# Image tokens normalised with features on the partitions, in one block with the attention

## The chip, the cores and the metric

One core of a Trainium2 chip runs the kernel. The metric is device time in microseconds (us); lower is better. Before the change it is 809.72 us, the median of three runs (809.3 to 811.62).

## The reference

Sixteen images (3x96x96) are cut into 36 patches each, projected to 128 features and normalised; the tokens go ahead of 128 text tokens, which makes 164 tokens an image. Then comes one block of attention (8 heads, the 25 largest scores of each row kept), and a mixture of experts (64 experts, six a token, two shared). Cut to what the change touches:

```python
main = proj(x, W_main, b_main)
xl = proj(_shift2d(x, 0, -SHIFT), W_sx, b_sx)
xr = proj(_shift2d(x, 0, SHIFT), W_sx, b_sx)
yu = proj(_shift2d(x, -SHIFT, 0), W_sy, b_sy)
yd = proj(_shift2d(x, SHIFT, 0), W_sy, b_sy)
tok = jnp.concatenate([main, xl, xr, yu, yd], axis=-1)
mu = jnp.mean(tok, axis=-1, keepdims=True)
var = jnp.mean(jnp.square(tok - mu), axis=-1, keepdims=True)
tok = (tok - mu) * jax.lax.rsqrt(var + EPS) * ln_g + ln_b
...
h = jnp.concatenate([tok, txt], axis=1)
h = h + attention(_layernorm(h))   # q, k, v; top 25 of 164 scores; softmax over those
h = h + ffn(_layernorm(h))         # 64 experts, six a token, two shared
```

## The kernel before

The kernel runs in four stages, each in a block of its own: `prologue` (image tokens), `attention` (with the router of the experts), `experts` and `combine`.

`prologue`. TensorE multiplies the patches (768 values, in six chunks of 128) by `w_all`, as 14 and then 2 images of 36 columns (line 221). ScalarE copies the result into `grid`, an 8x8 frame with a zero border for each image. Five products with the matrices of `perm`, each with the grid shifted by one place, put each feature's half patches together (line 229). ScalarE adds the bias; then TensorE transposes each image to tokens on 36 partitions (line 235), and VectorE does the layer norm on those: statistics, subtract and multiply (line 273), gain and shift (277, 280), and once more the statistics for the attention's own layer norm (284 to 296). The attention's block starts when the prologue's has ended on all engines.

`attention`. Images go in pairs, eight of them. For a pair, ScalarE normalises the text and the patches (672, 674), TensorE transposes them into `x_T` (features on partitions, 164 columns an image) and multiplies by the weights of q, k and v. POOL spreads q over the heads with a mask (`spread`, 862). The 2 x 1312 rows of scores are 21 tiles, in seven groups of three (`GROUPS`). For each group G: TensorE makes the scores two groups ahead, ScalarE copies them out of PSUM (731), VectorE finds the 25 largest by four rounds of maximum and replacement (940 to 979), ScalarE sums the kept ones and takes the exponentials of all (736 to 752), POOL masks them (877), TensorE transposes them (511, 512), ScalarE copies the transposes (761), and TensorE multiplies by v (`attend`).

The order is written by hand: on each engine `body(i, first, last)` goes over the seven groups of pair i, and each engine does the steps of several groups in a fixed order. ScalarE's round g sums group g-1, copies the transposes of g-2 and the scores of g+2:

```python
if not (first and g == 0):
    sum_kept((g - 1) % GROUPS, G - 1)
if not (first and g < 2):
    take_pt(i if g >= 2 else i - 1, (g - 2) % GROUPS, G - 2)
if not (first and g == 0):
    mark_kept((g - 1) % GROUPS, G - 1)
    exp_all((g - 1) % GROUPS, G - 1)
if g + 2 < GROUPS:
    copy_scores(i, g + 2, G + 2)
```

VectorE's group G waits for the copied scores and for POOL's mask product of group G-3 (four slots of buffers). `loop` unrolls the first three pairs and the last, and loops over the others. From the third pair on the router of the pair two before is done between the groups, and POOL scatters its tokens to `dispatch` in HBM.

SP issues, at the start of the attention's block, the router's constants, the six pieces of `w_gu` (expert weights), the zeros of `dispatch` and `w_d` of the shared experts; it waits for the end of the attention before `w_d` of the others.

## Time and profile before

| what | value |
|---|---|
| median of three runs | 809.72 us |
| the profiled execution | 812.85 us |
| its span | 811.0 us |
| busy: VectorE / POOL / TensorE / ScalarE | 606.7 / 504.1 / 502.2 / 440.5 us |
| instructions | 16783 |

The span is what the profiler recorded of the execution; 1.85 us lie around it. All times in the rows are from the span's start. A busy share is an average over the stages: the prologue (to 41 us), attention (to about 445 us), the tail of the router (to about 500 us), experts and combining.

### The profile page before, as it was taken

The page shows a single profiled execution, that of the slowest core. Times are in us where ns is not written, and L with a number is a line of the kernel's source. Part 1 is how long each engine was busy: PE and PEld are TensorE (multiplying, and loading weights), DVE is VectorE, ACT ScalarE, POOL GpSimd, SP SyncE. Part 2 cuts the span into 40 slices and gives each one's busy share as a digit, 9 for nine tenths or more (in the row PEclk, how much of TensorE's full clock was granted, in tenths as well). Part 3 has the DMA queues.
Part 4 walks back from the last instruction along what each step waited for, and adds up shares of the span by engine and source line. Part 5 has one row for each costly group of instructions (what it writes and reads, how often), then busy time and mean ns, then how long its engine had stood idle before and what let it go on. Part 6 is the DMA issues. An engine that isn't in the chain of part 4 may idle for free. (4 is left out here: it accounts for less than half of the span.)

```text
span 811.0 us, 16783 instructions
## 1 busy us (share of the span) xinstructions
PE 502.2 (62%) x3126; PEld 405.9 (50%) x3127; DVE 606.7 (75%) x3138; ACT 440.5 (54%) x1464; POOL 504.1 (62%) x628
## 2 busy tenths in 40 slices
PE   6054667676655757556465646577777776876172
PEld 3044455555544535445443334576767666775051
DVE  2939999999999998999997334466757656656088
ACT  1046877878777787778685430345544544544010
POOL 1033323468788686887868677177777777777353
PEclk9566567756777767678865558799998999999597
DMA  5089900001010010100101172344444444443195
GB/s 193 0 325 258 184 2 1 1 21 36 23 45 31 20 42 14 46 29 20 43 24 52 47 260 66 96 133 119 140 130 131 139 120 130 130 130 91 38 286 167
DMA packets 59243, 76.23 MB, mean 94 GB/s; under 512 B 11417, under 2 KB 48802, under 8 KB 58306
## 3 DMA queue, kind: packets, MB, share of 16 engines
...
q10 hardware_dynamic: 4802, 2.06, 1.0%
q8 instruction: 12, 0.20, 0.1%
...
## 5 line engine op out<-in xcount | busy, mean ns | idle before, releaser
L1493 POOL DMA_INDIRECT results<-y,dest x186 | 180.0, 968 | 73.8 <-issue 47.0
L511 PE MATMUL b_pt<-ident,e_all 128*82 128x128 f32 x168 | 61.3, 376 | 141.5 <-POOL e_all L877 141.5
L1184 POOL DMA_INDIRECT dispatch<-rec,rows_i x126 | 123.4, 979 | 38.7 <-issue 37.2
L1520 PE MATMUL b_gu<-xT,w_now 128*128 128x128 f32 x744 | 107.3, 291 | 14.3 <-DVE w_now L1608 13.8
L1570 ACT ACTIVATE y<-b_y,rec 128x128 f32<-128x128 f32 x186 | 58.5, 368 | 99.2 <-PE b_y L1530 72.3
L511 PEld LDWEIGHTS b_pt<-ident,e_all 128*82 128x82 f32 x168 | 26.9, 160 | 165.1 <-issue 157.9
L1520 PEld LDWEIGHTS b_gu<-xT,w_now 128*128 128x128 f32 x744 | 98.3, 206 | 16.8 <-issue 12.2
L967 DVE MATCH_REPLACE8 work<-top,work 128x164 f32<-128x164 f32 x336 | 101.7, 312 | 0.0
L877 POOL TENSOR_TENSOR e_all<-e_all,work 128x492 f32<-128x492 f32 x56 | 68.9, 1231 | 39.0 <-ACT e_all L752 38.3
L1624 DVE SCALAR_TENSOR_TENSOR chosen<-rec,before 128x64 f32<-128x64 f32 x186 | 40.5, 228 | 68.0 <-issue 45.0
L1530 PE MATMUL b_y<-w_d,hid 128*128 x372 | 65.5, 301 | 36.5 <-DVE hid L1613 26.6
L958 DVE MAX8 top<-work 128x8 f32<-128x164 f32 x336 | 87.3, 314 | 0.0
L1530 PEld LDWEIGHTS b_y<-w_d,hid 128*128 128x128 f32 x372 | 52.3, 203 | 46.4 <-issue 45.5
L761 ACT ACTIVATE w_d<-b_pt 82x768 f32<-82x768 f32 x56 | 44.7, 798 | 55.5 <-PE b_pt L512 55.5
L1608 DVE COPY w_now<-w_gu 128x256 f32 x186 | 58.2, 315 | 10.3 <-issue 5.9
L512 PE MATMUL b_pt<-ident,e_all 128*82 128x128 f32 x168 | 61.6, 377 | 0.0
L752 ACT ACTIVATE e_all<-scores,shift 128x164 f32<-128x164 f32 x168 | 59.6, 419 | 1.5 <-POOL shift L870 1.1
L940 DVE MAX8 top<-scores 128x8 f32<-128x164 f32 x168 | 43.8, 316 | 18.3 <-ACT scores L731 16.3
L739 ACT ACTIVATE kept<-top,neg_max 128x25 f32<-128x25 f32 x168 | 51.1, 306 | 1.8
L979 DVE MATCH_REPLACE8 work<-top,work 128x164 f32<-128x164 f32 x168 | 51.5, 312 | 0.0
L952 DVE MATCH_REPLACE8 work<-top,scores 128x164 f32<-128x164 f32 x168 | 50.9, 312 | 0.0
L1511 PE MATMUL b_xT<-ident,rec 128*128 128x128 f32 x186 | 38.5, 291 | 16.4 <-DMA rec<-dispatch 16.2
...
## 6 DMA issues: line engine op xcount, KB each, us to landing
...
patches<-in_patches SPq DMA_DIRECT2D x6, 288.0 KB, 6.2
```

The costliest lines, as they stand in the source:

```text
L511: pe.transpose(b_pt[0:HK, 0, t, :], pr[:, 0:HK], ident[:, :])
L512: last = pe.transpose(b_pt[0:HK, 1, t, :], pr[:, HK:L], ident[:, :])
L752: act.activation(e_all[:, slot(g), t, :], scores[:, slot(g), t, :], ACT.Exp, bias=shift[:, slot(g), t:t + 1]).then_inc(ea_ready, 1)
L877: po.tensor_tensor(e_all[:, slot(g), :, :], e_all[:, slot(g), :, :], work[:, slot(g), :, :], ALU.mult).then_inc(p_ready, 1)
L958: seen[t] = link(ve.max(top[:, s, t, 8 * rnd:8 * rnd + 8], work[:, s, t, :]))
L967: seen[t] = link(ve.match_replace(work[:, s, t, :], top[:, s, t, 8 * rnd:8 * rnd + 8], work[:, s, t, :], MARK))
L1184: po.indirect_dma_start(self.dispatch, bass.IndirectOffsetOnAxis(rows[0:m, t, k:k + 1], 0), rec[0:m, t, :], None).then_inc(sent, 16)
L1493: po.indirect_dma_start(results, bass.IndirectOffsetOnAxis(dest[:, j, t:t + 1], 0), y[:, j, t, :], None).then_inc(stored[j], 16)
L1520: last = pe.matmul(b_gu[j % 3][:, half, t, :], w_now[:, j % 3, t, half * D:(half + 1) * D], xT[:, j, t, :], start=True, stop=True)
L1530: last = pe.matmul(b_y[j % 3][:, t, :], hid[:, j, t, :], w_d[:, bass.ds(e[t], 1), :].rearrange("p a n -> p (a n)"), start=True, stop=True)
L1570: act.activation(y[:, j, t, :], b_y[j % 3][:, t, :], ACT.Copy, scale=rec[:, j, t, bass.ds(D + e[t], 1)]).then_inc(y_ready, 1)
L1608: ve.tensor_copy(w_now[:, j % 3, t, :], w_gu[:, bass.ds(e[t], 1), :].rearrange("p a n -> p (a n)")).then_inc(w_ready, 1)
```

## The change

The prologue's block goes; its work is a class `Tokens` whose methods are called inside the attention's block. Everything stays with features on the partitions: the matrices of `perm` are multiplied on the host by I - 1/128, so the five products give centred features; a sixth matrix centres the bias. ScalarE squares, a product with `avg` (1/128 everywhere) gives each column's variance on all partitions, and rstd is Exp(-0.5 Ln(var + eps)). The second layer norm is done the same way, from the product with `cg` (centring and gain). Its result is written to `x_T` or kept in `xp`, with no transpose; POOL's `patches(n)` copies a pair's 72 columns from `xp`. `h2_patch` gets the residual rows by eight transposes in the second pair.

The images go in two waves (`WAVES`): four ahead of the first scores (144 columns), twelve (432 columns) inside the groups of the first pair, the last of it in the second. The buffers lie in `w_gu`, so SP issues the expert weights only when they are free. `dispatch` is zeroed at the start, after POOL's clearings. VectorE takes the statistics of four texts first and of the other twelve before its first maximum, and spreads half of the first image's q; ScalarE no longer normalises patches in each pair, TensorE no longer transposes them, and one product adds a pair's patch residual in place of two. Weights q, k, v, o and the identity come as one array, `mats`, the columns of constants as `cols`.

```diff
+WAVES = ((0, 4), (4, B))
+WAVE = tuple((hi - lo) * NP_ for lo, hi in WAVES)
+COLS = tuple(slice(lo * NP_, hi * NP_) for lo, hi in WAVES)
...
+        flat = v["w_gu"][:, :, :].rearrange("p n d -> p (n d)")
...
+    def project(self, pe, w, bank, lo, hi):
+        for c in range(lo, hi):
+            if w == 0 and c % 3 == 0:
+                pe.wait_ge(self.w_in[c // 3], 16)
+                pe.wait_ge(self.p_in[c // 3], 16)
+            if w == 1 and c == 0:
+                pe.wait_ge(self.p_in[2], 16)
+            last = pe.matmul(bank[:, 0:WAVE[w]], self.w_all[:, c, :], self.patches[w][:, c, :],
+                             start=(c == 0), stop=(c == CHUNKS - 1))
+        if hi == CHUNKS:
+            last.then_inc(self.proj_done, 1)
+
+    def centre_bias(self, pe, bank):
+        pe.wait_ge(self.perm_in, 16)
+        pe.wait_ge(self.cols_in, 16)
+        pe.matmul(bank[:, 0:2], self.perm[:, 5, :], self.b_tok, start=True, stop=True).then_inc(self.cb_done, 1)
...
+    def shift(self, pe, w, bank):
+        lo, hi = WAVES[w]
+        pe.wait_ge(self.grid_ready, w + 1)
+        for s, (di, dj) in enumerate(((0, 0), (0, 1), (0, -1), (1, 0), (-1, 0))):
+            last = pe.matmul(bank[:, 0:WAVE[w]].rearrange("p (b i j) -> p b i j", i=6, j=6),
+                             self.perm[:, s, :], self.grid[:, lo:hi, 1 + di:7 + di, 1 + dj:7 + dj],
+                             start=(s == 0), stop=(s == 4))
+        last.then_inc(self.sum_done, 1)
...
+    def variance(self, pe, w, bank):
+        pe.wait_ge(self.sq_ready, 2 * w + 1)
+        if w == 0:
+            pe.wait_ge(self.cg_ready, 1)
+        pe.matmul(bank[:, 0:WAVE[w]], self.avg, self.sq[:, COLS[w]], start=True, stop=True).then_inc(self.var_done, 1)
...
+    def gained(self, pe, w, bank):
+        pe.wait_ge(self.c_ready, w + 1)
+        if w == 0:
+            pe.wait_ge(self.cg_ready, 2)
+        pe.matmul(bank[:, 0:WAVE[w]], self.cg, self.c[:, COLS[w]], start=True, stop=True).then_inc(self.m_done, 1)
...
+    def centre(self, act, w, bank):
+        if w == 0:
+            act.wait_ge(self.cb_ready, 1)
+        act.wait_ge(self.sum_done, w + 1)
+        act.activation(self.sq[:, COLS[w]], bank[:, 0:WAVE[w]], ACT.Square, bias=self.cb[:, 0:1]).then_inc(self.sq_ready, 1)
+        act.activation(self.c[:, COLS[w]], bank[:, 0:WAVE[w]], ACT.Identity, bias=self.cb[:, 0:1]).then_inc(self.c_ready, 1)
+
+    def scale(self, act, w, bank):
+        act.wait_ge(self.var_done, 2 * w + 1)
+        act.activation(self.lr[:, COLS[w]], bank[:, 0:WAVE[w]], ACT.Ln, bias=self.eps).then_inc(self.lr_ready, 1)
+        act.wait_ge(self.lr_ready, 2 * w + 1)
+        act.activation(self.r[:, COLS[w]], self.lr[:, COLS[w]], ACT.Exp, scale=-0.5).then_inc(self.r_ready, 1)
...
+    def gains(self, po):
+        po.memset(self.avg, 1.0 / D).then_inc(self.cg_ready, 1)
+        po.wait_ge(self.perm_in, 16)
+        po.wait_ge(self.cols_in, 16)
+        po.tensor_scalar(self.cg, self.perm[:, 5, :], self.gain, None, ALU.mult).then_inc(self.cg_ready, 1)
+
+    def scaled(self, po):
+        po.wait_ge(self.m_ready, 1)
+        po.wait_ge(self.r_ready, 3)
+        po.tensor_tensor(self.t[:, COLS[1]], self.m[:, COLS[1]], self.r[:, COLS[1]], ALU.mult).then_inc(self.t_ready, 1)
...
+    def normal(self, po, w):
+        po.wait_ge(self.c_ready, w + 1)
+        po.wait_ge(self.r_ready, 2 * w + 1)
+        po.tensor_tensor(self.xh[:, COLS[w]], self.c[:, COLS[w]], self.r[:, COLS[w]], ALU.mult).then_inc(self.xh1_ready, 1)
...
+                for half in range(2):
+                    lo, hi = 3 * half, 3 * half + 3
+                    sp.dma_start(tok.patches[0][:, lo:hi, :], a["patches_a"][:, lo:hi, :]).then_inc(tok.p_in[half], 16)
+                sp.dma_start(h_text[:, 0:4, :], a["txt"][:, 0:4, :]).then_inc(t_in[0], 16)
+                sp.dma_start(mats[:, 0:3, :], a["mats"][:, 0:3, :]).then_inc(m_in, 16)
+                sp.dma_start(h_text[:, 4:B, :], a["txt"][:, 4:B, :]).then_inc(t_in[1], 16)
+                sp.dma_start(tok.patches[1][:, :, :], a["patches_b"]).then_inc(tok.p_in[2], 16)
+                sp.dma_start(mats[:, 3:5, :], a["mats"][:, 3:5, :]).then_inc(r_in, 16)
+                sp.dma_start(rows[:, :], a["rows"]).then_inc(r_in, 16)
...
-                for lo in range(0, NE + NS, 11):
-                    sp.dma_start(v["w_gu"][:, lo:lo + 11, :], a["w_gu"][:, lo:lo + 11, :]).then_inc(v["weights_in"], 16)
-
+                sp.wait_ge(zeroed, 4)
                 sp.dma_start(v["dispatch"].rearrange("(e r) c -> r e c", e=NE)[0:P, :, :],
                              v["zeros"][:, :].rearrange("p (a c) -> p a c", a=1).broadcast_to([P, NE, REC])).then_inc(zeros_out, 16)
                 sp.dma_start(v["w_d"][:, NE:NE + NS, :], a["w_d"][:, NE:NE + NS, :]).then_inc(v["shared_in"], 16)
                 for t, n in ((regions, "region_all"), (names, "names"), (tile_no, "tile_no"),
                              (spare, "spare"), (part_no, "part_no")):
                     sp.dma_start(t[:, :], a[n]).then_inc(c_in, 16)
+                sp.wait_ge(tok.hp_ready, 2)
+                sp.wait_ge(tok.x_ready, 2)
+                sp.wait_ge(tok.var_done, 4)
+                for lo in range(0, NE + NS, 11):
+                    sp.dma_start(v["w_gu"][:, lo:lo + 11, :], a["w_gu"][:, lo:lo + 11, :]).then_inc(v["weights_in"], 16)
...
                 def project_q(n):
                     pe.wait_ge(xT_ready, n + 1)
+                    pe.sem_inc(marker, 1)
+                    pe.wait_ge(xP_ready, n + 1)
...
+                        if first and g < 2:
+                            tok.project(pe, 1, b_scores[2], 3 * g, 3 * g + 3)
+                        if g == 1 and isinstance(i, int) and i == 1:
+                            pe.wait_ge(tok.r_ready, 4)
+                            tok.turn(pe, 0, b_q)
...
+                        if g == 2 and first:
+                            pe.wait_ge(xT_ready, 2)
+                            tok.shift(pe, 1, b_x)
+                        if g == 2 and isinstance(i, int) and i == 1:
+                            pe.wait_ge(tok.hp_ready, 1)
+                            tok.turn(pe, 1, b_q)
...
+                        if g == 4 and first:
+                            pe.wait_ge(q_ready, 2)
+                            tok.variance(pe, 1, b_q)
+                            tok.gained(pe, 1, b_x)
...
+                        if g == 6 and first:
+                            pe.wait_ge(tok.r_ready, 3)
+                            tok.variance2(pe, 1, b_q)
+
+                tok.project(pe, 0, b_scores[0], 0, CHUNKS)
+                tok.centre_bias(pe, b_q)
+                tok.shift(pe, 0, b_scores[1])
+                tok.variance(pe, 0, b_scores[2])
+                tok.gained(pe, 0, b_scores[0])
+                pe.wait_ge(m_in, 16)
                 transposes(0)
+                tok.variance2(pe, 0, b_scores[1])
+                pe.wait_ge(tok.cb_ready, 1)
...
+                        if first and g == 1:
+                            deviation(1)
+                            tok.tokens(act, 0)
+                        if first and g == 2:
+                            tok.take_grid(act, 1, b_scores[2])
+                        if first and g == 3:
+                            tok.centre(act, 1, b_x)
+                        if first and g == 5:
+                            tok.scale(act, 1, b_q)
+                            tok.take_m(act, b_x)
+                        if first and g == 6:
+                            tok.square2(act, 1)
+                        if isinstance(i, int) and i == 1:
+                            if g == 0:
+                                tok.scale2(act, 1, b_q)
+                                tok.tokens(act, 1)
+                            if g == 2:
+                                tok.take_turned(act, 0, b_q)
...
+                tok.take_grid(act, 0, b_scores[0])
+                tok.take_bias(act, b_q)
+                act.wait_ge(tok.cols_in, 16)
+                deviation(0)
+                tok.centre(act, 0, b_scores[1])
+                tok.scale(act, 0, b_scores[2])
                 take_xT(0)
+                tok.square2(act, 0)
+                tok.scale2(act, 0, b_scores[1])
...
+                tok.gains(po)
+                for t, value in ((v["v_all"], 0.0), (v["zeros"], 0.0), (v["ones_sq"], 1.0)):
+                    po.memset(t.ap(), value).then_inc(zeroed, 1)
                 po.memset(top[:, :, :, :], MARK).then_inc(zeroed, 1)
+                router.constants(po)
...
+                def patches(n):
+                    po.wait_ge(v_done, n)
+                    if isinstance(n, int) and n < 3:
+                        po.sem_inc(marker, 1)
+                        po.wait_ge(tok.x_ready, 1 if n == 1 else 2)
+                    src = tok.xp[:, n * T2:(n + 1) * T2] if isinstance(n, int) else tok.xp[:, bass.ds(n * T2, T2)]
+                    po.tensor_copy(x_T[:, :, 0:NP_], src.rearrange("p (u t) -> p u t", u=2)).then_inc(xP_ready, 1)
...
+                        if g == 0 and isinstance(i, int) and i == 1:
+                            tok.inputs(po)
+                        if g == 1 and not last:
+                            patches(i + 1)
+                        if first and g == 0:
+                            po.wait_ge(mv_ready, 2)
+                            po.tensor_scalar(nbias_t[:, 4:B], mv_t[:, 4:B, 0], -1.0, None, ALU.mult).then_inc(neg_ready, 1)
+                        if first and g == 2:
+                            po.wait_ge(rstd_ready, 2)
+                            po.sem_inc(marker, 1)
+                            po.wait_ge(neg_ready, 1)
+                            po.tensor_tensor(nbias_t[:, 4:B], nbias_t[:, 4:B], rstd_t[:, 4:B], ALU.mult).then_inc(nb_ready, 1)
+                        if first and g == 5:
+                            tok.scaled(po)
+                            tok.biased(po)
+                        if first and g == 6:
+                            tok.normal(po, 1)
+
+                po.wait_ge(zeroed, 4)
+                po.wait_ge(router.set0, 11)
+                tok.normal(po, 0)
...
+                moments(0)
+                ve.wait_ge(rstd_ready, 1)
+                ve.wait_ge(mv_ready, 1)
+                ve.scalar_tensor_tensor(out=nbias_t[:, 0:4], in0=mv_t[:, 0:4, 0], scalar=-1.0, in1=rstd_t[:, 0:4],
+                                        op0=ALU.mult, op1=ALU.mult).then_inc(nb_ready, 1)
+                ve.wait_ge(nb_ready, 1)
+                for u in range(2):
+                    ve.tensor_scalar(xh_t[:, u, :], h_text[:, u, :], rstd_t[:, u:u + 1], nbias_t[:, u:u + 1],
+                                     ALU.mult, ALU.add).then_inc(xh_ready, 1)
+                tok.first_inputs(ve, b_scores[0], x_T, xP_ready)
+                ve.wait_ge(q_ready, 1)
+                ve.tensor_tensor(q_exp[:, 0, 0:H // 2, :],
+                                 q_T[:, 0, :].rearrange("p (a l) -> p a l", a=1).broadcast_to([P, H // 2, L]),
+                                 head_mask[:, 0:H // 2].rearrange("p (h a) -> p h a", a=1).broadcast_to([P, H // 2, L]),
+                                 ALU.mult).then_inc(qe_first, 1)
+                moments(1)
```

VectorE ahead of its first maximum, before, from the first statistics of the image tokens on. `ps_tok` and `h_patch` are those tokens on 36 partitions, `mv_p` and `sd_p` their mean, variance and deviation:

```order
L263 BN_STATS stats_p<-ps_tok 36x6 x16
L266 BN_AGGR mv_p<-stats_p 36x2 x16
L268 TENSOR_SCALAR mv_p<-mv_p 36x16
L270 RECIPROCAL sd_p<-sd_p 36x16
L273 TENSOR_SCALAR h_patch<-ps_tok,mv_p,sd_p 36x128 x16
L277 TENSOR_TENSOR h_patch<-h_patch,gain 36x2048
L280 TENSOR_TENSOR h_patch<-h_patch,shiftb 36x2048
L284 BN_STATS stats_p<-h_patch 36x6 x16
L287 BN_AGGR mv_p<-stats_p 36x2 x16
L289 TENSOR_SCALAR mv_p<-mv_p 36x16
L291 RECIPROCAL rstd_t<-sd_t 128x16
L293 RECIPROCAL rstd_p<-sd_p 36x16
```

The same place now. `w_gu` stands for the new buffers that lie in it:

```order
L1130 BN_STATS stats_t<-h_text 128x6 x4
L1133 BN_AGGR mv_t<-stats_t 128x2 x4
L1142 SCALAR_TENSOR_TENSOR nbias_t<-mv_t,rstd_t 128x4
L1146 TENSOR_SCALAR xh_t<-h_text,rstd_t,nbias_t 128x128 x2
L291 TENSOR_TENSOR w_gu<-b_scores,w_gu 128x144
L295 SCALAR_TENSOR_TENSOR x_T<-w_gu,cb 128x2x36
L295 SCALAR_TENSOR_TENSOR xp<-w_gu,cb 128x72
L1150 TENSOR_TENSOR w_d<-q_T,cols 128x656
L1130 BN_STATS stats_t<-h_text 128x6 x12
```

What dealt with 16 images of patches is now three instructions over at most 144 columns and half a spread of q (`w_d<-q_T,cols`); the statistics of twelve texts stand after that.

TensorE in rounds 0 and 1 of the first pair, before, behind the scores of groups 0 to 2. `b_v<-wv,x_T` makes v, `b_x` takes the transposes of the next pair, lines 494 to 501 are the scores of group 3, and 511 the first transpose of probabilities:

```order
L470 MATMUL b_v<-wv,x_T 82x128 x4
L454 MATMUL b_x<-ident,xh_p 128x36
L455 MATMUL b_x<-ident,xh_t 128x128
L454 MATMUL b_x<-ident,xh_p 128x36
L455 MATMUL b_x<-ident,xh_t 128x128
L494 MATMUL b_scores<-k_T,w_d 128x164
L496 MATMUL b_scores<-k_T,w_d 128x164
L497 MATMUL b_scores<-k_T,w_d 32x164
L501 MATMUL b_scores<-k_T,w_d 128x164
L511 MATMUL b_pt<-ident,e_all 82x128
```

The same place now:

```order
L495 MATMUL b_v<-mats,x_T 82x128 x4
L478 MATMUL b_x<-mats,xh_t 128x128 x2
L168 MATMUL b_scores<-w_gu 128x432 x3
L525 MATMUL b_scores<-k_T,w_d 128x164
L527 MATMUL b_scores<-k_T,w_d 128x164
L528 MATMUL b_scores<-k_T,w_d 32x164
L532 MATMUL b_scores<-k_T,w_d 128x164
L168 MATMUL b_scores<-w_gu 128x432 x3
L542 MATMUL b_pt<-mats,e_all 82x128
L543 MATMUL b_pt<-mats,e_all 82x128
```

Two pieces of three products over 432 columns (the second wave's projection) stand around the scores of group 3, ahead of the first probability transposes; the transposes of the patches are gone.

## Rows read from the trace of the kernel before

**Rows 1.** The page: totals of each engine (us, share, instructions).
```profile
PE 502.2 (62%) x3126; PEld 405.9 (50%) x3127; DVE 606.7 (75%) x3138; ACT 440.5 (54%) x1464; POOL 504.1 (62%) x628
```

**Rows 2.** Windows: busy us per engine, granted TensorE clock, DMA share, GB/s.
```profile
20.00:40.00 20.00, 2.06 (x19) 1.62 (x18) 18.61 (x81) 0.67 (x4) 0.00 (x0) 0.60 0.00 0
...
80.00:100.00 20.00, 12.87 (x74) 9.73 (x74) 19.55 (x112) 15.95 (x56) 7.27 (x8) 0.59 1.11 197
...
560.00:811.00 251.00, 160.84 (x1140) 142.50 (x1138) 155.78 (x629) 98.36 (x310) 170.80 (x189) 0.89 0.47 135
```

**Rows 3.** VectorE's waits, 54 to 445 us: total us, times, longest.
```profile
DVE top L940 <- ACT scores L731: 16.3, 5, 12.8
DVE rows_f L1319 <- PE b_q L1258: 8.6, 5, 2.2
```

**Rows 4.** Timeline, 0 to 85 us: start, duration, engine, line, instruction [idle before].
```profile
0.71 0.95 POOL L169 MEMSET v_all<- 82x1024 f32 x1 [0.29 <-POOLq L1845]
...
3.62 0.12 POOL L1152 MEMSET rows_f<- 128x24 f32 x1
...
6.30 8.67 PE L221 MATMUL ps_u<-patches,w_all 128*128 128x504 f32 x24 [6.30 <-DMA patches<-in_patches]
...
8.12 0.33 PEld L221 LDWEIGHTS ps_u<-patches,w_all 128*128 128x128 f32 x1 [0.51 <-issue]
8.96 0.33 PEld L221 LDWEIGHTS ps_u<-patches,w_all 128*128 128x128 f32 x1 [0.51 <-issue]
...
10.98 0.19 PEld L221 LDWEIGHTS ps_u<-patches,w_all 128*128 128x128 f32 x1 [0.23 <-issue]
11.40 0.19 PEld L221 LDWEIGHTS ps_u<-patches,w_all 128*128 128x128 f32 x1 [0.23 <-issue]
...
13.51 3.19 DVE L254 BATCH_NORM_STATS2 stats_t<-h_text 128x6 f32<-128x128 f32 x16 [11.47 <-DMA h_text<-in_txt]
...
16.73 1.17 DVE L257 BATCH_NORM_AGGREGATE mv_t<-stats_t 128x2 f32<-128x6 f32 x16
...
31.29 2.28 DVE L277 TENSOR_TENSOR h_patch<-h_patch,gain 36x2048 f32<-36x2048 f32 x1
...
41.83 0.98 POOL L849 MEMSET top<- 128x1056 f32 x1 [38.10 <-POOLq L164]
...
46.80 1.46 PE L460 MATMUL b_q<-x_T,wq 128*128 128x328 f32 x2 [0.53 <-ACT x_T L681]
...
48.30 0.53 ACT L687 ACTIVATE q_T<-b_q,bq 128x328 f32<-128x328 f32 x1 [1.55 <-PE b_q L460]
48.91 4.71 POOL L862 TENSOR_TENSOR w_d<-q_T,head_mask 128x1312 f32<-128x1312 f32 x2 [5.50 <-ACT q_T L687]
...
54.17 0.79 DVE L940 MAX8 top<-scores 128x8 f32<-128x164 f32 x3 [12.84 <-ACT scores L731]
```

**Rows 5.** DMA, 0 to 60 us: GB/s in 40 slices; issue, KB, us to landing.
```profile
GB/s 0 140 328 412 395 364 410 405 161 0 0 0 0 0 0 5 0 0 0 0 0 0 0 0 0 0 0 0 51 79 212 406 413 406 443 413 443 421 428 451
...
patches<-in_patches SPq DMA_DIRECT2D x6, 288.0 KB, 6.2
...
w_all<-in_w_all SPq DMA_DIRECT2D x1, 384.0 KB, 3.9
```

**Rows 6.** Timeline of ScalarE in the first pair, 57 to 112 us.
```profile
73.37 0.21 ACT L736 ACTIVATE neg_max<-top 128x3 f32<-128x3 f32 x1 [1.50 <-DVE work L979]
...
77.11 0.58 ACT L731 ACTIVATE scores<-b_scores 128x492 f32<-128x492 f32 x1
...
79.73 0.21 ACT L736 ACTIVATE neg_max<-top 128x3 f32<-128x3 f32 x1 [1.62 <-DVE work L979]
...
83.94 0.39 ACT L694 ACTIVATE k_T<-b_v,bk 128x164 f32<-128x164 f32 x1
```

**Rows 7.** The same of TensorE and of POOL.
```profile
66.27 1.85 PE L501 MATMUL b_scores<-k_T,w_d 128*128 128x164 f32 x6
...
77.09 1.23 POOL L877 TENSOR_TENSOR e_all<-e_all,work 128x492 f32<-128x492 f32 x1 [1.86 <-ACT e_all L752]
```

389 lines of the change are left out of this document (181 added, 208 removed).

## The prediction

> **What bounds the kernel now.** I read the page's totals, then the windows, then VectorE's waits, then the timeline of the first 60 us. The totals: of a span of 811.0 us VectorE is busy 606.7, the most of all engines [rows 1]. The windows show where that matters: from 80 to 100 us VectorE works 19.55 of 20 us, the others less; from 560 us on (experts and combining) no engine is full [rows 2]. So in the attention stretch VectorE's selection of the 25 largest scores sets the pace, and whatever delays its first maximum delays all that follows. The waits of the stretch 54 to 445 us say the same: 16.3 us for scores in five waits, 12.8 of them the one ahead of the first group [rows 3].
>
> The first maximum comes at 54.17 us [rows 4]. Until 41 us the prologue holds it: the text statistics are over at 17.9 (16.73+1.17), and then VectorE normalises 16 images with tokens on 36 partitions, two instructions over 2048 columns at 2.28 us each among them; from 20 to 40 us it is busy 18.61 us and nearly nothing else works [rows 2, 4]. From 46.80 us the chain to the first maximum is the usual one: q product 1.46, q copied 0.53, spread by POOL (two instructions in 4.71, 2.35 each), scores, copy, maximum.
>
> **What the change does to the start.** Only four images go ahead, with features on the partitions, and their statistics become products with a constant matrix, taken by ScalarE. I build the new chain from rows. TensorE's clock first: 128x504 weights follow at 0.84 us (8.12 to 8.96, the 1.2 GHz level) and later at 0.42 (10.98 to 11.40, 2.4 GHz), after 4 us of unbroken products [rows 4]. The new chain has pauses like the stretch from 46.80, so I take the lower level: 0.84/504 = 1.67 ns a column and pass, two passes a product; 144 columns make 0.48, with weights and end about 0.53. ScalarE: 164 columns take 0.39 and 492 take 0.58 [rows 6]; 144 make 0.38.
> - First halves of patches and weights: the old 384 KB landed 3.9 us after issue, and the old first product began at 6.30, behind those and a piece of 288 [rows 4, 5]. Now 408 KB stand ahead. I take 4.8, between 3.9 and 6.3.
> - Projection 6 x 0.53 = 3.2: 8.0. Grid copy 0.4: 8.4. Five shifted products 2.7: 11.1. Square 0.4: 11.5. Variance 0.75: 12.3. Ln and Exp 0.8: 13.1.
> - VectorE's first product 0.35: 13.5; square of it 0.7, as ScalarE first copies the text half: 14.2; variance again 0.75: 14.95; Ln and Exp 0.85: 15.8; the input to x_T 0.3: 16.1.
> - q product 1.46: 17.6. q copied 0.55: 18.2. VectorE spreads half of the first image itself: 656 elements at 2.28/2048 = 1.11 ns, 0.8: 19.0. On the score side 2.9 more (from POOL's first half done at 48.91 + 2.35 to the maximum at 54.17) gives 21.9; but VectorE also does the statistics of twelve texts there, 12 x 0.20 and 12 x 0.073 from 3.19 and 1.17 for 16 [rows 4], 3.4 with the waits: **22.4**.
>
> The table load stays one of the two before (it is under the DMAs), and the boundary between the blocks goes. POOL first waits for perm and cols: some 1.6 MB stand ahead of them on the two queues, moved by 7 us at the rates of [rows 5] (slices of 1.5 us), landed at perhaps 9. Then it does its clearings, 3.0 us from 0.71 to 3.74 and some 1.5 from 41.83 on in the old order [rows 4]: ready near 14 for a product that the Exp at 15.4 needs, 1 us of cover. If that cover fails, each microsecond counts. **Term 1: 54.17 - 22.4 = 31.8 us off.** Bounds: data at 3.9 and half of the 10.7 us of products at the upper level, 18.8; data at 6.3, POOL 1 us late, and 14 hand-overs dearer by 0.1 each, 26.3.
>
> **The second wave.** Twelve images, 432 columns, 0.72 us a pass and 1.44 a product at the lower level: 14 products, 20.2 us, half of that at the upper. They go between groups of the first pair, the first six around the scores of group 3. VectorE's groups last 6.36 us (79.73 - 73.37) [rows 6]. The cover: ScalarE copies scores at 77.11 to 77.69, POOL multiplies at 77.09 to 78.32 [rows 7], both in the round that begins at 73.37, and VectorE wants them two groups on, at 73.37 + 2 x 6.36 = 86.09: 8.4 and 7.8 us of room. ScalarE itself is idle 1.50 to 1.62 us a group [rows 6].
>
> I follow it cold, with rows: scores of three groups from 19.0 to 24.6 (a group is 1.85 [rows 7]), v and transposes 27.1, half A of the projection 31.4, scores of group 3, half B 37.6, so the probability transposes of group 0 end at 38.9 where ScalarE wanted them at 36.4. Its grid copy ends at 43.1; the shifted products, for which TensorE waits with the transposes of group 1 queued behind, at 50.3; ScalarE waits for those, POOL's product of group 2 ends at 55.2, and VectorE wanted it at 22.4 + 5 x 6.36 = 54.2. A stall of 1.0 us. ScalarE is 5 us behind then and makes it up in its idle share. Warm, there is none. **Term 2: +0.5**, between 0 and 1.0.
>
> The other additions cost nothing, and this covers them: ScalarE's ten instructions of 432 columns (0.6 each) and two of 512, at most three in a group, are under the room of 8 us; POOL has 3 us idle in each group of the first pair, and its four instructions of 432 columns take 1.1 each (1.23 for 492 [rows 7]). TensorE's waits for m, r and q come behind products that ScalarE finishes a group earlier; behind them stand scores two groups ahead. The first pair's last one, variance2, holds the scores of the next pair until ScalarE's round ends, 4 us of the 8. SP now holds the expert weights until the patch rows are turned, in the second pair, near 95 us; behind them only w_d of the routed experts waits, which wants the end of attention anyway, and the weights are there 300 us before their use. The zeros go out at 15 instead of 47 us: free. In each pair ScalarE and TensorE lose two small instructions each and POOL gains a copy of 0.3: nothing on VectorE. 0, with what is under rival 3.
>
> A rule against the change: POOL now does elementwise work. The row: 492 columns 1.23 us, 2.5 ns each, against VectorE's 1.11 [rows 4, 7]. The Trainium skill (GPSIMD Engine Reference, Performance versus the Vector engine) says to use VectorE for elementwise work, POOL being 1.96 times slower on one tensor_tensor. By that rule the four instructions would put 4 x 432 x 1.11 ns = 1.9 us on the engine that bounds, and the sum would come out at 780.3; by the rows they cost nothing where they are.
>
> **Sum**: 31.8 - 0.5 = 31.3 off the profiled execution, 812.85 to 781.55. The three timed runs have a median of 809.72, 3.1 below it; the same step gives **778.4 us**. Changes within 0.3% (2.4 us) can't be told from none.
>
> **Rivals.**
> 1. *The second wave shows.* Wholly exposed it costs 20.2 (TensorE), 7.4 (ScalarE), 4.4 (POOL), 1.7 (eight transposes) and 1 for hand-overs: 34.7 in place of term 2, or 812.6. For it: each engine waits in order, and groups of four engines hang on one product. Against: 8 us of room in each of eleven groups. A third exposed gives 789.5. Chance 0.10, 0.02 of it near no change.
> 2. *The start is longer*: DMA order (perm and cols behind four pieces) or POOL's clearings hold the chain, the first maximum at 27 to 30 us: 783 to 786. For it: no row shows two queues bringing these pieces, and the cover of the clearings is thin. Chance 0.07. Beside it: the Trainium skill (DMA: Bandwidth & Descriptors, Rules for kernel authors) wants 1 MiB or more a transfer, and these are 192 to 216 KB; interpolating its table (0.95 us for 64 KB, 6.15 for 1 MB) I estimate 6.8 us for four pieces one after the other, a microsecond behind my second halves, and the sum would be 779.5.
> 3. *More than the start.* VectorE waited 8.6 us for ranks in five pairs [rows 3], behind TensorE and ScalarE, which both lose work in each pair. Half to all of that gone: 774 to 770. Against: the rank waits hang on POOL's marks, too. Chance 0.08.
> 4. *Slower*: from 560 us on TensorE has 160.84 us of busy time at a granted 0.89 [rows 2]. Were the clock there the 0.59 of 80 to 100 us, the same products would take 242.6, 81.8 more. If all of that showed, the point from which the kernel is slower by 2.4 us is 33.7 more, a clock of 0.74. At 0.59, with half of the 90 us in which TensorE is idle there hiding some, 36.7 more: 815. Against: the stretch's own products and pauses are unchanged. Chance 0.03.
>
> **Numbers.** Forecast 0.72, its own bounds (start 18.8 to 26.3, stall 0 to 1.0) 774.3 to 782.8. Range 773.5 to 785.5: part of rivals 1 and 3 and all of 4 left out, under 0.2. Faster 0.95 (forecast, 2, 3, most of 1), same 0.02, slower 0.03 (4).
>
> **What would show it.** Right: VectorE's first maximum at 19 to 26 us, twelve text statistics directly before it; first-pair groups 6.4 us apart with at most one gap of about 1 us near group 5; the end of attention 31 us earlier and 440-us-on stretches of the old length; granted clock in the last 250 us 0.85 to 0.9. Wrong: a first maximum after 27 us (which engine's row is late names the term), gaps over 2 us ahead of several maxima in the first two pairs, with TensorE at the shifted products or ScalarE at transposes just before, or a last stretch of more than 253 us.

## The result and the profile after

The changed kernel takes 779.55 us (median of four runs, 778.54 to 780.28); the kernel before took 809.51 beside it (807.97 to 811.62). The ratio is 0.9629, with a 95% interval of 0.961 to 0.9648. The forecast was 778.4, in a range from 773.5 to 785.5.

The page's totals, which answer to [rows 1]:

```profile
span 777.5 us, 16676 instructions
...
PE 488.1 (63%) x3100; PEld 397.3 (51%) x3101; DVE 592.5 (76%) x3055; ACT 439.0 (56%) x1464; POOL 510.6 (66%) x644
```

VectorE lost 14.2 us of work and still leads. The windows that answer to [rows 2], in the same columns (the last stretch begins 30 us earlier, as the work does):

```profile
20.00:40.00 20.00, 15.11 (x63) 11.05 (x61) 19.11 (x110) 10.52 (x35) 6.33 (x7) 1.00 1.14 197
80.00:100.00 20.00, 14.88 (x99) 11.46 (x99) 16.75 (x95) 16.48 (x54) 5.55 (x8) 0.74 0.06 13
530.00:777.50 247.50, 160.55 (x1130) 142.87 (x1129) 155.40 (x624) 96.95 (x308) 168.70 (x187) 0.88 0.46 135
```

From 20 to 40 us, where VectorE used to normalise images alone, four engines now work on attention. The last stretch is what it was: 160.55 us of TensorE at 0.88 against 160.84 at 0.89. But from 80 to 100 us VectorE stands for 3.25 us, where it stood for 0.45 before. VectorE's waits from 24 to 413 us, the rows that answer to [rows 3], name them in the third line:

```profile
DVE rows_f L1488 <- PE b_q L1427: 6.6, 5, 1.8
DVE best L1448 <- ACT logits L1378: 4.3, 1, 4.3
DVE stats L1433 <- ACT h_patch L789: 3.2, 1, 3.2
```

The timeline of the first 26 us, to read against [rows 4]:

```profile
4.10 3.25 PE L168 MATMUL b_scores<-w_gu 128*128 128x144 f32 x12 [4.10 <-DMA w_gu<-in_w_all]
...
7.45 0.29 ACT L216 ACTIVATE w_gu<-b_scores 128x144 f32<-128x144 f32 x1 [3.56 <-PE b_scores L168]
...
9.67 0.56 PE L176 MATMUL b_q<-cols,w_gu 128*128 128x2 f32 x2 [2.33 <-DMA cols<-in_cols]
...
10.09 2.75 PE L182 MATMUL b_scores<-w_gu 128*128 128x144 f32 x10
...
11.17 3.81 DVE L1146 TENSOR_SCALAR xh_t<-h_text,rstd_t,nbias_t 128x128 f32<-128x128 f32 x2
...
14.26 0.57 POOL L958 MEMSET rec_b<- 128x579 f32 x1
...
15.09 0.31 DVE L291 TENSOR_TENSOR w_gu<-b_scores,w_gu 128x144 f32<-128x144 f32 x1
15.17 0.49 POOL L285 TENSOR_TENSOR w_gu<-w_gu 128x144 f32<-128x144 f32 x1 [0.33 <-ACT w_gu L234]
...
16.06 0.41 ACT L242 ACTIVATE w_gu<-w_gu,cb 128x144 f32<-128x144 f32 x1
...
16.52 0.85 PE L201 MATMUL b_scores<-w_gu 128*128 128x144 f32 x2 [0.77 <-ACT w_gu L242]
...
18.61 1.46 PE L485 MATMUL b_q<-x_T,mats 128*128 128x328 f32 x2 [1.24 <-DVE x_T L295]
...
21.43 2.41 DVE L1130 BATCH_NORM_STATS2 stats_t<-h_text 128x6 f32<-128x128 f32 x12
...
24.96 0.79 DVE L1076 MAX8 top<-scores 128x8 f32<-128x164 f32 x3 [0.18 <-DVE mv_t L1133]
```

There are two things to see. First, the projection ends at 7.35 us and ScalarE's copy of it at 7.74, but TensorE stands until `cols` is there and its next product begins at 9.67: 2.33 us of waiting, of which 1.9 lie behind the copy. Second, the last thing ahead of the first maximum is the statistics of twelve texts, as the prediction had it. The DMA issues of the first 12 us, against [rows 5]:

```profile
w_gu<-in_patches_a SPq DMA_DIRECT2D x2, 216.0 KB, 3.4
w_gu<-in_w_all ACTq DMA_DIRECT2D x2, 192.0 KB, 3.6
w_gu<-in_perm ACTq DMA_DIRECT2D x1, 384.0 KB, 7.4
...
cols<-in_cols ACTq DMA_DIRECT2D x1, 8.0 KB, 7.4
```

`cols` is 8 KB and needs 7.4 us; `perm`, issued at 1.64, needs as long and lands at about 9.0. The shifted products read `perm` themselves, so of the 1.9 us behind the copy some 1.3 belong to both pieces, and only the rest to `cols` alone.

The second wave, in TensorE, POOL and VectorE around groups 3 to 5 of the first pair; this answers to the groups of [rows 6, 7]:

```profile
28.20 2.34 PE L168 MATMUL b_scores<-w_gu 128*128 128x432 f32 x6
...
31.81 2.34 PE L168 MATMUL b_scores<-w_gu 128*128 128x432 f32 x6
...
43.23 6.11 PE L182 MATMUL b_x<-w_gu 128*128 128x432 f32 x10 [5.76 <-ACT w_gu L216]
44.05 0.78 DVE L1076 MAX8 top<-scores 128x8 f32<-128x164 f32 x3
...
50.40 0.79 DVE L1076 MAX8 top<-scores 128x8 f32<-128x164 f32 x3
52.38 1.23 POOL L993 TENSOR_TENSOR e_all<-e_all,work 128x492 f32<-128x492 f32 x1 [6.36 <-ACT e_all L823]
...
56.76 0.79 DVE L1076 MAX8 top<-scores 128x8 f32<-128x164 f32 x3
```

The maxima stay 6.35 to 6.36 us apart, and from the first pair's first maximum to the second pair's it is 45.05 us, as in the kernel before: in the first pair the wave is hidden. POOL's product of group 2 ends at 53.61 and VectorE wants it at 56.76.

Where the 33.5 us between the two spans (811.0 and 777.5) came from, by VectorE's first and last maximum of the attention:

| stretch | before | after | difference |
|---|---|---|---|
| start to first maximum | 54.17 | 24.96 | -29.2 |
| first to last maximum | 382.96 | 380.79 | -2.2 |
| last maximum to the end | 373.87 | 371.75 | -2.1 |

The medians differ by 30.0, not 33.5. The profiled execution of before took 812.85 us, 3.3 more than its median of 809.51, and that of after 779.31, close to its own. How the 3.3 us lie in the executions that were only timed, no trace shows. The -2.2 of the attention is itself a sum, of a second pair that is 1.9 longer and later pairs that are 4.1 shorter (more on both below). The -2.1 of the last stretch lies within what the same code varies by: from the last maximum to the end the changed kernel and its variants take 371.3 to 374.7 us.

### The profile page after: what moved, and what is told of

Read it like the earlier page. It is cut to its first block and busy times, and to the rows that moved or that the text cites. A ratio compares the mean times of both kernels' runs of the same rounds, so it can differ in the third digit from the quotient of the medians.

```text
span 777.5 us, 16676 instructions
## 1 busy us (share of the span) xinstructions
PE 488.1 (63%) x3100; PEld 397.3 (51%) x3101; DVE 592.5 (76%) x3055; ACT 439.0 (56%) x1464; POOL 510.6 (66%) x644
## 5 line engine op out<-in xcount | busy, mean ns | idle before, releaser
L542 PE MATMUL b_pt<-mats,e_all 128*82 128x128 f32 x168 | 57.2, 356 | 132.6 <-POOL e_all L993 132.6
L542 PEld LDWEIGHTS b_pt<-mats,e_all 128*82 128x82 f32 x168 | 25.4, 151 | 156.0 <-issue 152.3
L543 PE MATMUL b_pt<-mats,e_all 128*82 128x128 f32 x168 | 57.4, 357 | 0.0
L1680 PE MATMUL b_xT<-mats,rec 128*128 128x128 f32 x186 | 38.6, 292 | 18.2 <-DMA rec<-dispatch 17.8
L1724 ACT ACTIVATE xT<-b_xT 128x256 f32<-128x256 f32 x93 | 36.3, 390 | 22.4 <-PE b_xT L1680 19.2
## 6 DMA issues: line engine op xcount, KB each, us to landing
w_gu<-in_w_gu SPq DMA_DIRECT2D x6, 1408.0 KB, 14.2
```

The source lines that it names most:

```text
L542: pe.transpose(b_pt[0:HK, 0, t, :], pr[:, 0:HK], ident[:, :])
L543: last = pe.transpose(b_pt[0:HK, 1, t, :], pr[:, HK:L], ident[:, :])
```

## The experiments

The table has what each trace shows: first maximum, last maximum, the stretch between, the largest distance between two maxima in the second pair, and the median and ratio to before of each kernel's timed runs.

| kernel | first | last | between | distance | median | ratio (95%) |
|---|---|---|---|---|---|---|
| before | 54.17 | 437.13 | 382.96 | 8.56 | 809.51 | |
| after | 24.96 | 405.75 | 380.79 | 10.48 | 779.55 | 0.9629 (0.961-0.9648) |
| c0 | 24.77 | 405.09 | 380.32 | 10.04 | 779.8 | 0.963 (0.9604-0.9657) |
| c1 | 25.06 | 405.52 | 380.46 | 10.15 | 779.36 | 0.9616 (0.959-0.9642) |
| e1 | 23.00 | 403.33 | 380.33 | 10.04 | 777.26 | 0.9583 (0.9548-0.9618) |
| e2 | 24.80 | 403.00 | 378.20 | 7.14 | 777.75 | 0.9599 (0.9568-0.963) |
| e3 | 24.60 | 402.73 | 378.13 | 7.13 | 776.4 | 0.9586 (0.9556-0.9615) |
| e4 | 25.27 | 401.39 | 376.12 | 7.13 | 778.7 | 0.965 (0.9608-0.9692) |
| e5 | 24.81 | 405.14 | 380.33 | 8.19 | 780.13 | 0.9634 (0.9613-0.9655) |
| e6 | 41.93 | 418.96 | 377.03 | 7.13 | 794.56 | 0.9821 (0.9802-0.9839) |
| e7 | 22.20 | 401.29 | 379.09 | 7.88 | 775.95 | 0.957 (0.9547-0.9594) |
| e8 | 25.68 | 403.52 | 377.84 | 7.14 | 781.64 | 0.965 (0.9625-0.9676) |
| e9 | 20.01 | 400.39 | 380.38 | 10.08 | 774.69 | 0.9574 (0.9542-0.9606) |
| e10 | 22.51 | 400.69 | 378.18 | 7.14 | 776.21 | 0.959 (0.9568-0.9611) |

Two runs are the changed kernel again, c0 on the chip of e1 to e3 and c1 on that of e8 to e10.

> The changed kernel once more, as the measure for the runs beside it. Both theories: the ratio to the kernel before near 0.963, first maximum near 25.0 us, group 5 of the second pair 10.5 us after group 4.

> The changed kernel again, as the measure for the three beside it. First maximum 24.7 to 25.0 us, gap ahead of group 5 of the second pair 10.0 to 10.5, ratio near 0.963.

Both came back as after: 779.8 and 779.36, first maximum at 24.77 and 25.06. The kernels e4 to e7 ran on a third chip, without the changed kernel beside them; each ratio is to the kernel before on the same chip. Single runs of one kernel spread over 5.4 us in c1 (775.5 to 780.9) and over 9.6 in e4 (776.11 to 785.67), so the traces' stretches say more than the medians where a microsecond or two is at stake.

**e1: the late `perm` and `cols`.** SP holds the large loads back until `perm` and `cols` have landed.

```diff
+                sp.wait_ge(tok.perm_in, 16)
+                sp.wait_ge(tok.cols_in, 16)
                 sp.dma_start(h_text[:, 4:B, :], a["txt"][:, 4:B, :]).then_inc(t_in[1], 16)
```

> SP holds the twelve later texts, the later patches and the weights behind the arrival of perm and cols. Theory (TensorE stands still from 7.35 to 9.67 us because perm and cols share the queues with those large loads): perm and cols land near 7.5, the bias product starts there, the first maximum comes 1.5 to 2.2 us earlier, near 23.0, and the time falls by as much. Rival (perm and cols come last on ScalarE's queue and are late by their own size and latency): they land at 9.3 or later, the first maximum stays within 0.5 us of 25.0. Second rival: the later texts now land too late for the twelve statistics at 21.4 us, and the first maximum moves back behind them.

From e1's timeline:

```profile
7.96 0.35 PE L176 MATMUL b_q<-cols,w_gu 128*128 128x2 f32 x2
...
8.30 1.49 PE L182 MATMUL b_scores<-w_gu 128*128 128x144 f32 x10
...
9.26 4.01 DVE L1148 TENSOR_SCALAR xh_t<-h_text,rstd_t,nbias_t 128x128 f32<-128x128 f32 x2
...
12.55 0.57 POOL L960 MEMSET rec_b<- 128x579 f32 x1
...
13.20 0.29 DVE L291 TENSOR_TENSOR w_gu<-b_scores,w_gu 128x144 f32<-128x144 f32 x1
```

Both pieces need 5.7 us here instead of 7.4. TensorE no longer waits for them, and the shifted products begin 1.79 us earlier and run at 0.149 us a pass instead of 0.275. So the products end at 9.79, 3.05 us earlier. The first maximum comes only 1.96 earlier, and the last one 2.42. Against c0, on the same chip, it is 1.77 and 1.76. What took part of it back stands in the third row: VectorE normalises texts for 4.01 us, and its next product, which the chain wants, begins at 13.20, although ScalarE had delivered at 11.61. The first maximum is where it was expected, near 23.0. The wait for `perm` and `cols` is shown to be on the path, and what is late next with it; e1 releases the two together and does not tell which of them was worth how much.

**e3: POOL's clearings.** They run ahead of the product that makes `cg`, for which POOL waits for `perm` and `cols`, and no longer behind it.

```diff
-                tok.gains(po)
                 for t, value in ((v["v_all"], 0.0), (v["zeros"], 0.0), (v["ones_sq"], 1.0)):
...
                 po.memset(rec_b[:, :, :], 0.0).then_inc(set0, 1)
+                tok.gains(po)
```

> POOL does its clearings ahead of its wait for perm and cols, not behind it. Theory (VectorE's two products for xh_t took 3.81 us because POOL cleared buffers at the same time, and neither is on the path): they fall under 0.6 us, POOL's first product is ready at the same time, and the first maximum and the time stay within 0.3 us. Rival 1: the text half is on the path, and the first maximum comes earlier by 0.5 us or more. Rival 2: the zeros of dispatch go out at 8 us and not at 12.5 and hold up the loads: first maximum later.

The timeline of e3:

```profile
10.34 2.75 PE L182 MATMUL b_scores<-w_gu 128*128 128x144 f32 x10
...
11.43 0.60 DVE L1146 TENSOR_SCALAR xh_t<-h_text,rstd_t,nbias_t 128x128 f32<-128x128 f32 x2
...
15.34 0.31 DVE L291 TENSOR_TENSOR w_gu<-b_scores,w_gu 128x144 f32<-128x144 f32 x1 [3.31 <-ACT w_gu L234]
...
15.69 0.41 ACT L242 ACTIVATE w_gu<-w_gu,cb 128x144 f32<-128x144 f32 x1
```

The two instructions on the texts fall from 3.81 to 0.60 us with nothing changed but the time of the clearings. VectorE's product stands 5.00 us behind the start of the shifted products in both kernels (15.34 - 10.34 and 15.09 - 10.09), so up to there nothing is saved. Behind it something is: in the changed kernel ScalarE first copies the transposed texts, which are late, and its square (line 242) begins 0.97 us behind the product (16.06); in e3 it is 0.35 (15.69). From the start of the shifted products to the first maximum e3 takes 14.26 us, and after, c0 and c1 14.87 or 14.88. So the slow texts cost 0.6 us on the path. The first maximum is only 0.17 ahead of c0's because `perm` and `cols` came 0.45 later in e3. It was expected within 0.3 us; the time, expected within 0.3 too, came out 3.4 lower (776.4 against 779.8), with an attention 2.2 us shorter, of which more under e2 and e8. The Trainium skill (SBUF — State Buffer, Who interferes with whom) says that VectorE and GpSimd share a pair of ports, that `tensor_scalar` can take both of VectorE's, and that the one that comes second is then blocked for the other's whole instruction. The changed kernel's trace agrees that they collide: the clearings kept their length (0.94 and 0.97 us there, 0.95 and 0.98 in [rows 4]), and VectorE lost 3.2 us. It also shows the block to outlast one instruction: VectorE's pair ends at 14.98, 0.15 behind the last of the whole row of clearings (14.83), and in e1 at 13.27, 0.15 behind 13.12.

**e9: e1 and e3 together.**

> The large loads behind perm and cols, and POOL's clearings first. Theory (with the loads held, the text half at 4.0 us on VectorE became the last link, and POOL's clearings make it slow): it falls to 0.6, and the first maximum comes at 20.5 to 21.8 us, 3 us or more ahead of the changed kernel; the time is 3 to 4.5 us less. Rival (the zeros, let go at 8 us, hold up the texts or perm): 22 us or later.

```profile
8.33 1.49 PE L182 MATMUL b_scores<-w_gu 128*128 128x144 f32 x10
...
9.40 0.60 DVE L1148 TENSOR_SCALAR xh_t<-h_text,rstd_t,nbias_t 128x128 f32<-128x128 f32 x2
...
11.74 0.31 DVE L291 TENSOR_TENSOR w_gu<-b_scores,w_gu 128x144 f32<-128x144 f32 x1 [1.73 <-ACT w_gu L234]
...
14.30 0.82 PE L487 MATMUL b_q<-x_T,mats 128*128 128x328 f32 x2 [1.24 <-DVE x_T L295]
...
20.01 0.79 DVE L1078 MAX8 top<-scores 128x8 f32<-128x164 f32 x3 [0.18 <-DVE mv_t L1135]
```

With both, VectorE's product comes at 11.74 instead of 13.20, the rest of the chain still runs at the pace of TensorE's upper level (q in 0.82 instead of 1.46 us), and the first maximum is at 20.01, 5.05 us ahead of c1's and a little ahead of what was expected. The last maximum is 5.13 us ahead, the span 5.5 (772.1 against 777.6), the median 4.7. Not all of the 5.05 is the work of the two edits. In c1 the shifted products begin at 10.19, 1.86 later; the other 3.2 us come behind their start, and most of those from TensorE's level, as e10 will show. e9 has the lowest median of all, 774.69 us; the intervals of its ratio and of c1's still overlap a little, while the traces' starts do not.

**e2, e8: the new wait in the second pair.** VectorE waits there for the statistics' input, `h_patch` (3.2 us; 1.32 at the same place before), behind TensorE's output projection. The first theory was that the extra turn of the patch rows (lines 207 and 258) delays TensorE and ScalarE, with ScalarE's lateness from an earlier round as its rival. e2 moves the second turn two rounds later:

```diff
-                        if g == 2 and isinstance(i, int) and i == 1:
-                            pe.wait_ge(tok.hp_ready, 1)
-                            tok.turn(pe, 1, b_q)
...
+                        if g == 4 and isinstance(i, int) and i == 1:
+                            pe.wait_ge(q_ready, 3)
+                            tok.turn(pe, 1, b_q)
...
+                        if g == 5 and isinstance(i, int) and i == 1:
+                            tok.take_turned(act, 1, b_q)
```

> The second half of the turned patch rows goes from rounds 2 and 3 of the second pair to rounds 4 and 5. Theory (the 1.9 us that group 5 of the second pair loses against the kernel before come from TensorE's and ScalarE's second turn ahead of the residual's copy): the gap from group 4 to group 5 falls from 10.5 to 8.6 to 9.3 us, and nothing later grows by as much; time 1.2 to 1.9 us less. Rival (ScalarE is behind from scale2 and tokens in round 0): the gap falls by less than 0.7.

The distance fell from 10.04 to 7.14 us, further than either theory had it, but so it did in e3, which left the turns and ScalarE's earlier round where they were (7.13). In both, TensorE's granted clock was 1.00 from 83 to 98 us. That gave a third theory, that the clock is low there, and e8 was made: the turns of after, and three products whose result nothing uses, where TensorE stood idle.

```diff
+                        if g == 1 and isinstance(i, int) and i == 1:
+                            for k in range(3):
+                                pe.matmul(b_scores[2][:, 0:WAVE[1]], tok.avg, tok.sq[:, COLS[1]], start=True, stop=True)
```

> Three products of 432 columns, whose result nobody reads, follow the first attend product of round 1 in the second pair, where TensorE stands idle for 3 us. Theory (the 10.0 us gap ahead of group 5 is there because TensorE's clock falls to 1.2 GHz in rounds 1 to 3, so that residual and turns end late; kernels that kept 2.4 GHz there had 7.1): the granted clock from 84 to 96 us stays at the upper level and the gap falls to 7.1 to 8, though TensorE has 2.2 us more to do. Rival (the turns' work on TensorE makes the gap): it grows to 11 or more, as there is more work ahead.

The windows of after, and its TensorE and VectorE on either side of the wait:

```profile
86.00:89.00 3.00, 2.92 (x12) 2.61 (x12) 3.00 (x18) 2.05 (x8) 0.32 (x2) 0.50 0.00 0
89.00:92.00 3.00, 1.45 (x17) 0.59 (x16) 3.00 (x18) 2.91 (x10) 1.22 (x1) 0.50 0.01 3
92.00:95.00 3.00, 2.87 (x13) 2.66 (x14) 3.00 (x19) 1.87 (x10) 0.20 (x1) 0.50 0.00 0
```

```profile
86.08 0.41 PE L542 MATMUL b_pt<-mats,e_all 128*82 128x128 f32 x1 [3.43 <-POOL e_all L993]
...
99.49 0.49 DVE L1433 BATCH_NORM_STATS2 stats<-h_text 128x6 f32<-128x128 f32 x2 [3.25 <-ACT h_patch L789]
```

The same windows of e8:

```profile
86.00:89.00 3.00, 0.75 (x17) 0.41 (x16) 3.00 (x19) 2.91 (x10) 1.23 (x1) 1.00 0.00 0
89.00:92.00 3.00, 2.29 (x19) 2.29 (x20) 3.00 (x17) 2.66 (x11) 0.20 (x1) 1.00 0.01 3
92.00:95.00 3.00, 2.70 (x17) 1.82 (x15) 3.00 (x18) 2.90 (x8) 1.23 (x1) 1.00 0.00 0
```

In after TensorE stands 3.43 us and then works at 0.50, 1.2 GHz, in the windows from 86 to 95 us that lead to the wait. With 2.44 us of added work in that pause it works at 1.00, the wait is gone and the distance is 7.14. More work and less waiting: the clock is shown to be the cause of the wait, and the turn, which e8 and e3 keep, does not make it. In e5 one of the three windows is at 0.51, the next at 0.92, and the distance is between, 8.19. That the filler raised the level is less sure, as one trace of e8 stands beside e3, which had 1.00 without it. The Trainium skill (TensorE: Matmul & The Clock Gate, What's actually happening) says that the gate follows how busy TensorE has lately been; e8's trace agrees with that, 1.00 with the filler against 0.50.

The gain did not reach the time. e8's attention is 2.6 us shorter than c1's (377.84 against 380.46), but its first maximum came 0.6 later, and its median of 781.64 is 2.3 above c1's. Its profiled run, at 777.9, was its fastest, so no trace shows where the others lost; that stays open. So does whether the filler is worth having.

**e4, e5: the later pairs.** The pairs from the third on took 4.1 us less than before. Before, each pair had two transposes and two activations more (the patches). Each was put back alone, with results that nothing uses, to see which of them the 4.1 us come from.

```diff
                     for u in range(2):
+                        pe.transpose(b_x[:, u * L:u * L + NP_], xh_t[0:NP_, u, :], ident[0:NP_, 0:NP_])
```

> Two transposes of 36 rows are given back to TensorE in each pair, into columns that nobody reads. Theory (the 4 us won in the third to seventh pair, gaps of 7.5 where 8.0 to 9.0 stood, come from TensorE, which reaches the rank product earlier): half or more of the 4 us come back, the time rises by 1.5 to 4 us. Rival (they come from ScalarE's two activations less): under 1 us comes back.

```diff
+                        act.activation(xh_more[:, u, :], h_text[0:NP_, b, :], ACT.Identity, bias=nbias_t[0:NP_, ...],
+                                       scale=rstd_t[0:NP_, ...])
```

> Two activations of 36 rows are given back to ScalarE in each pair, into a buffer that nobody reads. Theory (the 4 us of the later pairs come from TensorE): under 1 us comes back. Rival (they come from ScalarE): half or more of the 4 us comes back, the time rises by 1.5 to 4 us.

The attention by pairs, from a pair's first maximum to the next pair's (the last column from the third pair's first maximum to the last one; the first pair is 45.05 to 45.07 us in all fourteen traces):

| kernel | second pair | third pair on |
|---|---|---|
| before | 47.24 | 290.67 |
| after | 49.18 | 286.56 |
| c0 | 48.74 | 286.53 |
| c1 | 48.84 | 286.57 |
| e3 | 45.82 | 287.25 |
| e4 | 45.83 | 285.23 |
| e5 | 46.88 | 288.40 |

With more work on TensorE the later pairs became shorter, not longer: 1.3 us below c0's. So e4 gives TensorE's transposes no part in the 4.1 us; its own gain is not explained, and its median, 778.7, does not show it. With ScalarE's activations back they became 1.9 us longer than c0's, just under the half that was asked for, and longer than in every other variant (285.2 to 287.5); the total stayed at 380.33 only because the second pair was 1.9 shorter, its clock being low for a shorter time. This points to ScalarE for a part of the 4.1 us but does not show it: e5 has one trace, kernels with the same work there differ by 1.3 us (286.14 in e6, 287.46 in e7), and TensorE's granted clock was lower too (0.73 from 300 to 390 us, against 0.79 in c0).

The wait of the second pair shows in the sum. The attention is 376.1 to 378.2 us long where the distance is 7.13 or 7.14 (e2, e3, e4, e6, e8, e10), 379.1 where it is 7.88 (e7), and 380.3 to 380.8 where it is 8.19 to 10.48 (after, c0, c1, e1, e5, e9). The medians do not follow this order.

**e6: the second wave fully exposed.** All its pieces were moved ahead of the first q: projection, shifted products, variances, ScalarE's and POOL's parts. The core of it, on TensorE:

```diff
                 pe.wait_ge(tok.cb_ready, 1)
+                tok.project(pe, 1, b_scores[2], 0, CHUNKS)
+                pe.wait_ge(xT_ready, 1)
+                tok.shift(pe, 1, b_x)
+                tok.variance(pe, 1, b_q)
+                tok.gained(pe, 1, b_x)
+                pe.wait_ge(tok.r_ready, 3)
+                tok.variance2(pe, 1, b_q)
+                pe.wait_ge(tok.r_ready, 4)
                 project_q(0)
```

> The second wave of twelve images goes ahead of the first q product, whole but for the tokens and the turns; nothing is hidden behind the first pair. Theory (the first pair hides it all, and its cost in the open is the one worked out from rows, 20.2 us on TensorE at the lower clock level, half at the upper, some 5 on ScalarE and 4 on POOL): the first maximum comes 18 to 30 us later, at 43 to 55, and the time is 797 to 808. Rival (the wave is cheap in the open, under 12 us, as dense products run at the upper level and engines overlap): first maximum before 37 us.

The first maximum came at 41.93, 17.2 us later than c0's, between the two ranges that were expected (43 to 55, or before 37), and the median at 794.56, 14.8 more than c0's. So between the groups the wave hides some 15 to 17 us. From e6's timeline:

```profile
23.73 3.86 PE L182 MATMUL b_x<-w_gu 128*128 128x432 f32 x10 [0.71 <-ACT w_gu L216]
```

The ten passes take 3.86 us, under 0.39 each, where the price of rival 1 had 0.72.

**e7, e10: all edits.** e7 is e1, e2 and e3 together; e10 is e7 with the filler of e8.

> The large loads later, the second turn later and the clearings first, together. Theory: the gains of the three add, 2.7 to 4 us under the changed kernel's ratio of 0.963, so about 0.959. Rival: with zeros of dispatch issued at 8 us they stand ahead of or beside the held loads, and the twelve statistics or the projection wait: no gain over the changed kernel.

> All four edits: loads, clearings, late turn and the filler products. Theory: first maximum as in the run with loads and clearings, and a gap of 7.1 ahead of group 5 of the second pair: 4.5 to 6 us under the changed kernel, ratio 0.956 to 0.957. Rival: the clock's level in later pairs shifts with every edit, by as much as the gap brings, and the ratio is no better than with loads and clearings alone.

Neither has a lower median than e9, and the ratios do not tell the three apart (0.957 for e7, as expected; 0.959 for e10, above its 0.956 to 0.957; 0.9574 for e9). e10's attention is 2.2 us shorter than e9's (378.18), but its start is 2.5 longer (22.51), and its timeline says why:

```profile
7.84 0.56 PE L176 MATMUL b_q<-cols,w_gu 128*128 128x2 f32 x2 [0.28 <-DMA cols<-in_cols]
...
8.26 2.75 PE L182 MATMUL b_scores<-w_gu 128*128 128x144 f32 x10
...
16.16 1.46 PE L487 MATMUL b_q<-x_T,mats 128*128 128x328 f32 x2 [1.24 <-DVE x_T L295]
```

`cols` is as early as in e9 and the shifted products begin 0.07 earlier, but the same ten passes take 2.75 us instead of 1.49, and q 1.46 instead of 0.82. e10 has nothing else ahead of that point than e9, so at which of its two paces TensorE works in the first 15 us can differ where the work is the same, and is worth 2.5 us. So e10, at the lower pace like c1, says what the two edits of e9 bring by themselves: the shifted products begin 1.93 us earlier than c1's and from there to the first maximum it is 14.25 instead of 14.87, together 2.55 us. The edits add up, and the other 2.5 of e9's 5.05 are TensorE's pace. In e7 `cols` also came later (8.99). What decides the pace there was not found: in e9 and e1, at the upper pace, the projection ends at 7.9 and `cols` is there at once; in e10 TensorE stands 0.28 us and in after 2.33, both at the lower one; but in e5, with 2.07 us of standing, the ten passes took 1.58 us, mostly at the upper pace.

## Why the prediction was right, and where it missed

- **The bound.** That VectorE's first maximum sets the pace of all that follows held: e1's 1.8 us and e9's 5.0 at the first maximum reach the last one as 1.8 and 5.1, and e6's 17.2 as 13.9 with an attention 3.3 shorter.
- **Term 1, 31.8 us off, measured 29.2.** The first maximum came at 24.96, not 22.4, inside the bounds of 18.8 and 26.3. Of the 2.56 us, 1.7 were lost at one step: the prediction let the shifted products begin at 8.4, behind the grid copy, though it had itself put `perm` and `cols` "at perhaps 9" and used that for POOL alone. The shifts read `perm`, which landed at about 9.0; TensorE's product for `cb` (line 176), which stands ahead of them, wants `cols` too and began at 9.67. That is the DMA order of rival 2, in small. Another 0.8 came between shifts and q: from 11.1 to 16.1 the prediction had 5.0 us, and the trace has 5.77 (12.84 to 18.61). Some 0.6 of that is the late texts ahead of ScalarE's square, since the same stretch takes 5.16 in e3 (13.09 to 18.25). The projection (ended at 7.35, forecast 8.0), the shifted products at the lower level (2.75 against 2.7), q (1.46) and the order at the end (statistics last, 6.35 us from q to the maximum against 6.3) were as worked out.
- **POOL's clearings.** Forecast as ready near 14 with 1 us of cover; ready at 14.83 and wanted at 15.17, 0.34 of cover. What the prediction did not see is that they hold up VectorE meanwhile, 3.2 us. Of that 0.6 us reached the path (e3), and the rest was hidden only because `perm` and `cols` were late and TensorE slow: in e1 it held VectorE's product until 13.20.
- **Term 2, a stall of 0.5, measured none.** The projection's halves ran at 0.39 us a pass (2.34 for six), where the prediction had 0.72; the shifted products ran mostly at the lower level and ended at 49.34 instead of 50.3. POOL's product of group 2 ended at 53.61 instead of 55.2, and VectorE came for it at 56.76, 3.15 us later.
- **The rest at zero.** It held for the second wave's instructions on ScalarE and POOL: the first pair is 45.05 us long before and after, and 45.07 in e6, which has none of them there. The Trainium skill (GPSIMD Engine Reference, Performance versus the Vector engine) would have had POOL's elementwise work on VectorE, at a sum of 780.3. This trace speaks against that here: POOL's instructions of 432 columns take 1.10 to 1.38 us each in the first pair, and no group of it is longer for them. No run put them on VectorE. The estimate from the Trainium skill (DMA: Bandwidth & Descriptors, Bandwidth), second halves at 6.8 us and a sum of 779.5, is not borne out either: the projection runs without a pause from 4.10 to 7.35. What was not forecast is the wait of the second pair, 10.48 us between maxima against 8.56 before. That is 1.9 us lost in the second pair, behind a low clock. The later pairs, where the prediction had put the lost work on TensorE and ScalarE at nothing, took 4.1 less; what gave them back stays open (e4, e5).
- **The sum.** 31.3 us were forecast for the profiled execution and 33.5 measured, and 30.0 between the medians. The number fits better than its terms, and that is luck: the start gave 2.6 us less than forecast, no stall gave 0.5 more, and the attention and the stretch behind it, both forecast as unchanged, were 2.2 and 2.1 shorter than in a profiled run of before that was itself 3.3 above its median.
- **The rivals.** Rival 1 did not occur, and e6 shows that its price of 34.7 us for full exposure was twice too high (17.2 at the first maximum, with the turns and tokens still hidden): it took 0.72 us a pass, where e6 has under 0.39 for the shifts, and no overlap between engines. Rival 3, on the rank waits: they fell from 8.6 to 6.6 us in five waits, which is 2.0 of 8.6, less than the half it asked for; whether the lost work on TensorE and ScalarE did it stays open: the same five waits are 5.3 us in e4 and 7.8 in e5, but 6.2 to 7.5 in the variants with no work put back. Rival 4 did not occur (0.88 against 0.89).
